# Shifted-window attention: window pairs two at a time, scores a whole chunk ahead

### What does this kernel compute?

```python
# B = 4 images, 56 x 56 tokens, C = 64 channels, NH = 8 heads of HD = 8, windows of 7 x 7 (N = 49 tokens)
qkv = (xw @ p['qkv_w'].T + p['qkv_b']).reshape(B_, N, 3, NH, HD).transpose(2, 0, 3, 1, 4)
q, k, v = (qkv[0], qkv[1], qkv[2])
attn = jnp.einsum('bhnd,bhmd->bhnm', q * SCALE, k)
attn = attn + p['rpb'][rpi].transpose(2, 0, 1)[None]     # and a mask in the shifted block
attn = jax.nn.softmax(attn, axis=-1)
o = jnp.einsum('bhnm,bhmd->bhnd', attn, v).transpose(0, 2, 1, 3).reshape(B_, N, C)
```

### What does the change do?

The probabilities `P` get eight places instead of four, one set of four per chunk parity. TensorE takes the pairs by two: two transposes, two scores of the next chunk, two weighted sums, and then the projection of queries and keys (first half of the turn) or of values (second half). All four scores of a chunk are now issued a chunk ahead; before, scores 0 to 2 were. VectorE's four steps in a turn all belong to chunk n + 1, but for the sum and division of the pair before. ScalarE copies two transposes in a row, and its exponentials are those of the next chunk.

```diff
-                P = psb("P", [128, 4, NH, SLOT])
+                P = psb("P", [128, 8, NH, SLOT])
...
@@ TensorE @@
                             def main(now, then=None):
                                 if not now:
-                                    scores(0, 0, 0)
-                                    scores(0, 1, 0)
-                                    scores(0, 2, 0)
+                                    for g in range(4):
+                                        scores(0, g, 0)
                                     return
                                 n, b, w, k = now
-                                transposes(n, 0)
-                                scores(n, 3, k)
-                                weighted(n, 0, k)
-                                transposes(n, 1)
-                                scores(n + 1, 0, 1 - k)
-                                head_keys(*then)
-                                weighted(n, 1, k)
-                                transposes(n, 2)
-                                scores(n + 1, 1, 1 - k)
-                                weighted(n, 2, k)
-                                transposes(n, 3)
-                                scores(n + 1, 2, 1 - k)
-                                head_values(*then)
-                                weighted(n, 3, k)
+                                for g in (0, 2):
+                                    transposes(n, g, k)
+                                    transposes(n, g + 1, k)
+                                    scores(n + 1, g, 1 - k)
+                                    scores(n + 1, g + 1, 1 - k)
+                                    weighted(n, g, k)
+                                    weighted(n, g + 1, k)
+                                    if g:
+                                        head_values(*then)
+                                    else:
+                                        head_keys(*then)
...
@@ ScalarE @@
                                 evacuate(n, 0)
-                                exponentials(n, 2)
+                                evacuate(n, 1)
                                 values(n + 1, 1 - k)
-                                exponentials(n, 3)
-                                evacuate(n, 1)
+                                exponentials(n + 1, 0, 1 - k)
                                 head_keys(*then)
                                 evacuate(n, 2)
-                                exponentials(n + 1, 0)
-                                exponentials(n + 1, 1)
                                 evacuate(n, 3)
+                                exponentials(n + 1, 1, 1 - k)
+                                exponentials(n + 1, 2, 1 - k)
                                 e.wait_ge(on["outputs_ready"].sem, on["outputs_ready"].at(n + 1))
                                 e.nop(nofuse=True)
                                 e.copy(tokens(b, w), slots(O[:].rearrange("c (s t) -> c s t", s=NW))).then_inc(on["outputs_evacuated"].sem, 1)
+                                exponentials(n + 1, 3, 1 - k)
...
@@ VectorE @@
+                            def step(early, late):
+                                take_maxima(*early[0:2])
+                                if late:
+                                    sum_up(*late)
+                                shift_scores(*early)
+                                if late:
+                                    divide(*late)
...
-                                for early, late in (((n, 2), (n, 1)), ((n, 3), (n, 2)),
-                                                    ((n + 1, 0), (n, 3)), ((n + 1, 1), (n + 1, 0))):
-                                    take_maxima(*early)
-                                    sum_up(*late)
-                                    shift_scores(*early)
-                                    divide(*late)
+                                for g in range(4):
+                                    step((n + 1, g, 1 - k), (n + 1, g - 1, 1 - k) if g else (n, 3, k))
```

More of the change, by code:

```diff
@@ L558, in _ @@
                         def _(e):
-                            e.nop(nofuse=True).then_inc(on["probs_transposed"].sem, 4)
+                            e.nop(nofuse=True).then_inc(on["probs_transposed"].sem, 8)
                             def head_keys(n, b, w, k):
@@ L586, in scores, with transposes @@
                                 last.then_inc(on["scores_ready"].sem, 1)
-                            def transposes(n, g):
+                            def transposes(n, g, k):
                                 e.wait_ge(on["probs_normalised"].sem, on["probs_normalised"].at(4 * n + g + 1))
@@ L592, in transposes @@
                                     last = e.transpose(T[g % 2][:, 128 * hp:128 * hp + 128],
-                                                       P[:, g, 2 * hp:2 * hp + 2].rearrange("q h t -> q (h t)"), ident[:])
+                                                       P[:, 4 * k + g, 2 * hp:2 * hp + 2].rearrange("q h t -> q (h t)"), ident[:])
                                 last.then_inc(on["probs_transposed"].sem, 1)
@@ L657, in head, with exponentials @@
                                     values(n, k)
-                            def exponentials(n, g):
+                            def exponentials(n, g, k):
                                 e.wait_ge(on["shifted"].sem, on["shifted"].at(4 * n + g + 3))
-                                e.activation(P[:, g, :, 0:WN], P[:, g, :, 0:WN], ACT.Exp).then_inc(on["exponentials_ready"].sem, 1)
+                                e.activation(P[:, 4 * k + g, :, 0:WN], P[:, 4 * k + g, :, 0:WN], ACT.Exp).then_inc(on["exponentials_ready"].sem, 1)
                             def evacuate(n, g):
-                                e.wait_ge(on["probs_transposed"].sem, on["probs_transposed"].at(4 * n + g + 5))
+                                e.wait_ge(on["probs_transposed"].sem, on["probs_transposed"].at(4 * n + g + 9))
                                 e.copy(pT[:, g % 2], T[g % 2][:, :]).then_inc(on["probs_evacuated"].sem, 1)
@@ L668, in main @@
                                 if not now:
-                                    exponentials(0, 0)
-                                    exponentials(0, 1)
+                                    for g in range(4):
+                                        exponentials(0, g, 0)
                                     return
@@ L695, in take_maxima, with shift_scores, sum_up, divide @@
                                                 axis=AX, op=ALU.max).then_inc(on["maxima_ready"].sem, 1)
-                            def shift_scores(n, g):
+                            def shift_scores(n, g, k):
                                 e.wait_ge(on["maxima_ready"].sem, on["maxima_ready"].at(4 * n + g + 1))
                                 e.wait_ge(on["probs_transposed"].sem, on["probs_transposed"].at(4 * n + g + 1))
-                                e.tensor_tensor(P[:, g, :, 0:WN], S[g % 2][:, 0:NH * WN].rearrange("q (h t) -> q h t", h=NH),
+                                e.tensor_tensor(P[:, 4 * k + g, :, 0:WN], S[g % 2][:, 0:NH * WN].rearrange("q (h t) -> q h t", h=NH),
                                                 mx[:, g % 2].unsqueeze(2).broadcast_to([128, NH, WN]), ALU.subtract).then_inc(on["shifted"].sem, 1)
-                            def sum_up(n, g):
+                            def sum_up(n, g, k):
                                 e.wait_ge(on["exponentials_ready"].sem, on["exponentials_ready"].at(4 * n + g + 1))
-                                e.tensor_reduce(out=total[:, g % 2], in_=P[:, g, :, 0:WN], axis=AX, op=ALU.add).then_inc(on["exponentials_summed"].sem, 1)
-                            def divide(n, g):
+                                e.tensor_reduce(out=total[:, g % 2], in_=P[:, 4 * k + g, :, 0:WN], axis=AX, op=ALU.add).then_inc(on["exponentials_summed"].sem, 1)
+                            def divide(n, g, k):
                                 e.wait_ge(on["exponentials_summed"].sem, on["exponentials_summed"].at(4 * n + g + 1))
@@ L710, in divide @@
                                 e.wait_ge(on["sums_inverted"].sem, on["sums_inverted"].at(4 * n + g + 1))
-                                e.tensor_tensor(P[:, g, :, 0:WN], P[:, g, :, 0:WN],
+                                e.tensor_tensor(P[:, 4 * k + g, :, 0:WN], P[:, 4 * k + g, :, 0:WN],
                                                 inverse[:, g % 2].unsqueeze(2).broadcast_to([128, NH, WN]), ALU.mult).then_inc(on["probs_normalised"].sem, 1)
+                            def step(early, late):
[5 more added lines that the diff above has]
+                                    divide(*late)
                             def main(now, then=None):
                                 if not now:
[L716 to L720, removed]
+                                    for g in range(4):
+                                        step((0, g, 0), (0, g - 1, 0) if g else None)
                                     return
```

(14 more changed lines are left out.)

### Where does the old version spend its time?

The page is one execution under the profiler, slowest core; times in us unless marked ns, Lnnn a source line. Parts: engine busy times, 40 slices in busy tenths (PEclk is TensorE's granted clock), DMA queues, the critical chain, the costliest instruction groups (busy, mean ns, idle before and its releaser), DMA issues. The chain is left out here.

```text
span 2641.3 us, 44355 instructions
## 1 busy us (share of the span) xinstructions
PE 2223.6 (84%) x16456; PEld 1046.1 (40%) x16456; DVE 1704.6 (65%) x3431; ACT 1205.4 (46%) x2166; POOL 865.5 (33%) x465
## 2 busy tenths in 40 slices
PE   3259999894799978966899899999999999389997
PEld 0135555442355534432333333334333335344443
DVE  5668999776599976764455545555565564756664
ACT  1246666564466644662233333333333333056664
POOL 4746666424466654230000000000000002736665
PEclk9999999896699988975799999999999998589999
DMA  0000000000000000011000000000000000000000
GB/s 24 4 0 1 0 0 0 3 1 4 1 0 0 0 0 4 1 42 31 0 1 1 1 1 1 1 1 0 1 1 1 1 1 1 0 16 12 12 11 15
DMA packets 8772, 12.82 MB, mean 5 GB/s; under 512 B 4087, under 2 KB 6188, under 8 KB 8396
## 3 DMA queue, kind: packets, MB, share of 16 engines
q1 hardware_dynamic: 8652, 11.20, 1.7%
HBM read 4.77 MB, written 3.21 MB: 3 GB/s over the span
## 5 line engine op out<-in xcount | busy, mean ns | idle before, releaser
L248 POOL TENSOR_TENSOR stat<-stat,neghalf 112x8 f32<-112x8 f32 x112 | 186.6, 1666 | 1309.7 <-DVE stat L222 1305.6
L1246 ACT ACTIVATE pexp<-bank 128x448 f32<-128x448 f32 x672 | 314.6, 549 | 578.2 <-PE bank L1171 507.0
L1281 DVE TENSOR_REDUCE tmx<-bank 128x1 f32<-128x896 f32 x300 | 327.4, 1091 | 305.6 <-PE bank L1153 304.1
L548 POOL TENSOR_TENSOR kbd<-ksb,heads 64x3136 f32<-64x3136 f32 x70 | 387.4, 5534 | 261.5 <-ACT ksb L642 261.5
L1153 PE MATMUL bank<-kno,qp 64*128 64x448 f32 x1400 | 359.9, 589 | 60.2 <-DVE tmx L1281 45.7
L1193 PE MATMUL bank<-pexp,vst 128*64 128x448 f32 x1344 | 296.4, 555 | 0.0
L1171 PE MATMUL bank<-qp,kno 64*128 64x448 f32 x1344 | 286.9, 541 | 0.0
L584 PE MATMUL bank<-kbd,qwin 113*64 113x392 f32 x1060 | 243.0, 539 | 0.2
L1153 PEld LDWEIGHTS bank<-kno,qp 64*128 64x128 f32 x1400 | 113.9, 191 | 273.2 <-DVE tmx L1281 211.4
L694 DVE TENSOR_REDUCE mx<-bank 128x8 f32<-128x392 f32 x262 | 147.5, 563 | 94.4 <-PE bank L584 93.9
L661 ACT ACTIVATE P<-P 128x392 f32<-128x392 f32 x262 | 141.6, 540 | 130.0 <-DVE P L700 129.9
(11 more groups left out here) (167 smaller groups left out, 3281.4 us busy)
## 6 DMA issues: line engine op xcount, KB each, us to landing
kno<-kno SPq DMA_DIRECT2D x4, 784.0 KB, 7.3
out<-xr SPq DMA_DIRECT2D x28, 112.0 KB
px<-in_x SPq DMA_DIRECT2D x4, 196.0 KB
ew<-in_ew SPq DMA_DIRECT2D x3, 256.0 KB
biasT<-in_ext SPq DMA_DIRECT2D x1, 704.0 KB
biasQ<-in_extq SPq DMA_DIRECT2D x1, 704.0 KB
qwin<-in_ident SPq DMA_DIRECT2D x32, 9.4 KB
w<-in_w SPq DMA_DIRECT2D x6, 64.0 KB, 2.2
```

What stands on the lines that cost most here:

```text
L248: e.tensor_tensor(stat[:, 4, :], stat[:, 3, :], neghalf[:], ALU.pow).then_inc(on["rstd_ready"].sem, 1)
L548: e.tensor_tensor(kbd[0:C, k], ksb[:, :, 0:WN].unsqueeze(2).broadcast_to([C, NW, NH, WN]), heads[:].unsqueeze(1).unsqueeze(3).broadcast_to ...
L1246: e.activation(pexp[:, t % 8], S[t % 4][:, 0:HALF], ACT.Exp).then_inc(on["attn_exponentials"].sem, 1)
L1281: e.tensor_reduce(out=tmx[:, s, c // 2:c // 2 + 1], in_=M[:, :, 0:HALF], axis=mybir.AxisListType.XY, op=ALU.max).then_inc(on["side_taken"] ...
```

### What were the times without the change?

| what | value |
|---|---|
| time, three runs | 2632.37, 2633.14, 2637.82 us |
| profiled execution | 2643.05 us, span 2641.3 us |
| granted TensorE clock, mean | 0.924 |
| busy: PE / DVE / ACT / POOL | 84% / 65% / 46% / 33% |
| DVE L694, maxima | 262 times, 563 ns |
| ACT L661, exponentials | 262 times, 540 ns |
| POOL L548, keys by head | 70 times, 5534 ns, 261.5 us idle before them |
| TensorE's waits for `pT` (L604 from L665), 265 to 330 us | 2.0 us in 7 waits |

### What was predicted before the run?

The ring making the next chunk's keys was taken to become the limit at 10.56 us a chunk: 2633 us, plus 66 us inside the passes, minus 3 us for pass starts, gives 2696 us; 8 in 10 between 2676 and 2714.

### What happened to the run time?

Change in run time: +3.5%.

The changed kernel takes 2729.35 us, the median of four runs (2721.82 to 2733.45), beside 2634.34 us for the kernel before (2632.37 to 2637.82): a ratio of 1.035, 95% interval 1.0328 to 1.0372. It is slower by 95 us; 63 were forecast, and the time lies above the range of 2676 to 2714. The profiled execution took 2727.54 us with a span of 2725.7 us.

What follows compares the result with a forecast made beforehand.

Steps and rivals of the forecast that it cites:

- 63 were forecast: Whole kernel: 63 us slower, from +66 us inside the three passes and -3 us for starting them; slower had chance 0.92.
- the ring: Scores 0, projection, key copy, GpSimd's product, next scores 0: 9.03 us before the change, claimed to become the limit after it.
- 0.4 us of slack: Between the 9.03 us from scores 0 to next scores 0 and the chunk's 9.42 us before the change.
- 1.53 us of work moved ahead of the projection: On TensorE, scores 1 (0.81 us) and weighted sums 0 and 1 (0.36 us each) come before the query and key projection.
- The ring's length: Scores 0 to next scores 0 after the change: claimed to grow by 1.53 us to 10.56 us.
- +66 us inside the passes: Steady part of the three passes: about 61 intervals, each 1.08 us longer (mean chunk 9.48 to 10.56 us).
- the 0.24 us that the loop's jump costs every fourth chunk: Where the loop jumps back: 9.65 us against 9.42 before; claimed to disappear in TensorE's new wait.
- The gain that was to be had: TensorE's waits for copies of transposed probabilities: 0.3 us a chunk saved, about 2614 us if the key product doesn't limit.
- VectorE and ScalarE have room: Both engines were claimed to fit their work into a chunk of 10.56 us.

### Why was the prediction right in its direction and too small in its size?

**The main cause.** In the changed kernel the query and key projection of the next but one chunk (eight windows) stands later on TensorE, behind both scores and both weighted sums of the half turn. It starts a chain (key copy on ScalarE, a 5.54 us product on GpSimd) that the next chunk's scores wait for. This ring, from one chunk's first scores over projection, copy and product to the next chunk's first scores, became the limit: 10.35 us a chunk at full clock against 9.49 before. With the projection alone put back behind the first scores, on TensorE and ScalarE, the kernel took 2632.47 us instead of 2729.35, the time of the kernel before (2636.95 us beside it), with pairs still two at a time. The new wait also lets TensorE's clock fall in 21 of the 59 steady chunks, which costs 31 us more.

**Finding the ring: right.** The forecast was that 0.4 us of slack would be used up by 1.53 us of work moved ahead of the projection. TensorE's scores, which had no wait to speak of, wait 88.2 us for the key product after the change. With the product halved and the whole changed order kept, the chunk fell to 9.23 us and the kernel to 2626.11 us; neither the pairing nor the order of exponentials and copies is the cost.

**The ring's length: right but for 0.2 us.** It was put at 10.56 us, with 0.81 us for a pair's scores and 0.36 us for its weighted sums, as issued one at a time, and 0.05 us from the product to the scores. Two at a time they take 1.47 us (scores at 290.43, sums at 291.90) and 0.59 us (projection at 292.49), so the projection starts 2.06 us behind the first scores and not 2.34. The ring measured 2.06 + 2.63 + 5.54 + 0.12 = 10.35 us. The forecast of +66 us inside the passes counted 61 intervals at 1.08 us; measured are 59 x 0.86 = 51 us. Some 13 of the 15 us between them are the ring's 0.2 us. The other two intervals, the third of each long pass, took 11.50 and 11.55 us before already, and together did not grow (11.92 and 10.36 us).

**The step that failed: every chunk priced at the full clock.** The sum gave all 61 intervals the same time and had no term for what TensorE's new wait does; the 0.24 us that the loop's jump costs every fourth chunk was to disappear in it. It does, but that wait, 1.7 us in each chunk, also lets the clock fall. From 302.25 us on, after the idle stretch from 299.00 to 300.80, the granted clock is 0.50, 1.2 GHz instead of 2.4, until shortly before 309.60; the projection takes 2.07 us instead of 1.12, and it lies on the ring, so the chunk takes 11.70 us. Where the clock has fallen by the start of the scores, these and the weighted sums take 3.65 us instead of 2.06, and the chunk 11.97. 21 of 59 steady chunks are such, for 31 us. Filling most of the wait with ten needless transposes a chunk left the ring as it was, held the clock at 1.00, brought every chunk to 10.27 to 10.38 us and the kernel to 2695.35 us, 34 us less than the change alone. 51 and 31 us make 82 of the 84.4 us between the two profiled spans.

**Partly luck.** The kernel with the filled wait stands 58 us above the kernel before that ran beside it (53 by the profiled spans), where 63 were forecast. So the forecast was nearly that of the change with a steady clock, but only because the ring was taken 0.2 us too long: with its measured length the sum would have given some 13 us less, and missed by more. The medians differ by 95 us, the profiled spans by 84.4; these 11 us lie in which execution was profiled, and no run resolves them.

In words of the Trainium skill, page "TensorE: Matmul & The Clock Gate", section "What's actually happening": "the default state is throttled, and activity releases the throttle." The trace agrees as far as it shows: the clock, 0.50 from 303.20 to 307.10 us with TensorE busy throughout, is 1.00 again from 309.60 on. The section "A second HAM failure mode: psum-queue depth-cycling" of the same page of the Trainium skill tells of short idle times of TensorE between groups of matmuls, frequent enough that its clock swings between the two levels, and of what that costs between the bursts. This trace has such a case with another cause, a wait for GpSimd: 1.72 us of 10.35, 21 long chunks.

**The gain that was to be had: small, as forecast, but not for the reason given.** The forecast was 0.3 us a chunk, from waits for the copies of transposed probabilities that would go. They did go in the changed kernel, but behind the longer wait. With the product halved the new order gave 9.23 us a chunk against 9.49, and those waits were there again, 0.23 us a chunk, where the kernel before had 8.9 us in 31 waits from 200 to 500 us, 0.28 a chunk. What fits the gain better is TensorE's own work: scores and weighted sums of two pairs in a row are issued in less time, an estimate of 4 x 0.14 = 0.6 us less a chunk by the figures of the ring above (1.47 and 0.59 us for two, against 0.81 and 0.36 for one). No run tested this alone. At 9.23 us VectorE waits 0.55 us a chunk for exponentials that ScalarE now takes behind two copies, and its profile shows no other regular wait there. The forecast's "VectorE and ScalarE have room" held at 10.35 us.

### What carries over to other kernels?

Before operations are grouped on a full engine, follow what each of them starts on other engines: the one whose result comes back latest (here the projection, 8.2 us from its start to the finished product) should stay first in its group, and the engines behind it in their order as well. When a change makes TensorE wait regularly, as here 1.7 us in 10.35, price the chunk twice, once at the full clock and once with the operations on the critical ring at half of it. A cheap test told the two losses apart here: fill the wait with work that nobody needs, and what comes back, 34 us of 95, was the clock.

### What did the runs show of the hardware that had not been expected?

- A TensorE wait of 1.7 us in each 10.35 us chunk was enough for the clock to fall, but not each time: in the first pass eight steady chunks in a row ran at the full clock with that wait, and from then on mostly every second one took 11.6 to 12.0 us. In the second pass one chunk of 12.14 us came first, then eight of 10.36 us, then the same alternation. With 0.62 us of idle time ahead of the scores, in the kernel with the projection put back and in the one with ten transposes more, no fall showed in the steady chunks of the two long passes. Which chunk is hit can't be read from the wait, and waits between the two lengths were not tried.
- Here a fall of the clock cost only what lay on the limiting ring. At 302.25 to 309.60 us TensorE's own work took some 3.2 us longer (scores to the second weighted sums 8.81 us, 300.78 to 309.59, against 5.60, 290.43 to 296.03), but the chunk grew by 1.35 us.
- Scores and weighted sums issued two pairs in a row take 0.73 and 0.29 us a pair (1.47 and 0.59 us for two) instead of the 0.81 and 0.36 seen one at a time before the change.
